# Gather and scatter tables of a routed MoE numbered by partition first

### What is the reference?

```python
x = x + _L0_attn_ref(_layernorm(x, axis=-1), ...)
x = x + _L0_ffn_ref(_layernorm(x, axis=-1), ...)
...
    probs = jax.nn.softmax(logits, axis=-1)
    top_p, top_i = jax.lax.top_k(probs, K)
...
    for e in range(E):
        h = jax.nn.silu(xf @ w1[e] + b1[e]) * (xf @ w2[e] + b2[e])
        y = h @ w3[e] + b3[e]
        out = out + combine[:, e, None] * y
```

### Which lines change?

The row of token tile n, choice k, partition p in both tables is now (p * 2 + k) * 16 + n; it was k * 2048 + n * 128 + p. The table of normalized rows has twice the rows; its rows of choice 1 are filled by a copy of `x`, 1 MB from memory to memory, issued by SyncE ahead of the router and bias loads. The gather's indices have the choice bit cleared. A final load brings both choices of a chunk, so there are four of 512 KB. In both tables the four rows of a chunk that belong to one partition are now one run of 2 KB.

```diff
--- before.py
+++ after.py
@@ -57,7 +57,7 @@
     TO_INTEGER = 1.5 * 2 ** 23
     QUARTERS = 4
 
-    xn2_d = nc.dram_tensor("xn2_rows", (T, C), f32, kind="Internal").ap()
+    xn2_d = nc.dram_tensor("xn2_rows", (K * T, C), f32, kind="Internal").ap()
     z_d = nc.dram_tensor("expert_rows", (K * T, C), f32, kind="Internal").ap()
     bias_d = nc.dram_tensor("bias_rows", (3, 2, E * F), f32, kind="Internal").ap()
 
@@ -155,7 +155,8 @@
         hidT_psum, hh_ready, hl_ready = sem("hidT_psum"), sem("hh_ready"), sem("hl_ready")
         y_psum, y_ready = sem("y_psum"), sem("y_ready")
         y_out = [sem("y_out0"), sem("y_out1")]
-        z_in = [[sem(f"z_in{k}_{c}") for c in range(NC)] for k in range(K)]
+        z_in = [sem(f"z_in{c}") for c in range(NC)]
+        xn2_fill = sem("xn2_fill")
         z2_scaled = sem("z2_scaled")
         gates_ready, mixed, out_ready, out_stored = sem("gates_ready"), sem("mixed"), sem("out_ready"), sem("out_stored")
 
@@ -277,6 +278,8 @@
             load_tokens(3)
             for k in range(RING):
                 load_weights(k)
+            sp.dma_start(xn2_d.rearrange("(p k n) c -> p k (n c)", k=K, n=NT)[:, 1],
+                         x_d.rearrange("(p n) c -> p (n c)", n=NT)).then_inc(xn2_fill, 16)
             sp.dma_start(router[:], router_d).then_inc(router_in, 16)
             sp.dma_start(b_raw[:, 0], b1_d.rearrange("e (q f) -> (e q) f", q=P // E)).then_inc(bias_in, 16)
             sp.dma_start(b_raw[:, 1], b2_d.rearrange("e (q f) -> (e q) f", q=P // E)).then_inc(bias_in, 16)
@@ -304,10 +307,9 @@
             sp.wait_ge(y_out[0], 16 * ((NS + 1) // 2))
             sp.wait_ge(y_out[1], 16 * (NS // 2))
             for c in range(NC):
-                for k in range(K):
-                    sp.dma_start(tiles(zrow[:, k], c),
-                                 z_d[k * T + c * CW:k * T + (c + 1) * CW].rearrange("(n p) c -> p n c", p=P))\
-                      .then_inc(z_in[k][c], 16)
+                sp.dma_start(zrow[:, :, c * CT:(c + 1) * CT],
+                             z_d.rearrange("(p k n) c -> p k n c", k=K, n=NT)[:, :, c * CT:(c + 1) * CT])\
+                  .then_inc(z_in[c], 16)
             for c in range(NC):
                 sp.wait_ge(out_ready, c + 1)
                 sp.dma_start(out_d.rearrange("(n p) c -> p n c", p=P)[:, c * CT:(c + 1) * CT], tiles(xs, c))\
@@ -329,9 +331,9 @@
                             pattern=[[1, P]], channel_multiplier=-1).then_inc(pool_step, 1)
             g.iota(iota_f[:], pattern=[[1, P]], base=0, channel_multiplier=0,
                    allow_small_or_imprecise_dtypes=True).then_inc(pool_step, 1)
-            g.iota(kn_id[:], pattern=[[P, KN]], base=0, channel_multiplier=0,
+            g.iota(kn_id[:], pattern=[[1, KN]], base=1, channel_multiplier=0,
                    allow_small_or_imprecise_dtypes=True).then_inc(pool_step, 1)
-            g.iota(p_id[:], pattern=[[0, 1]], base=1, channel_multiplier=1,
+            g.iota(p_id[:], pattern=[[0, 1]], base=0, channel_multiplier=KN,
                    allow_small_or_imprecise_dtypes=True).then_inc(pool_step, 1)
             pool.wait_ge(pool_step, 10)
             g.memset(spare[:], 0.0).then_inc(pool_step, 1)
@@ -468,6 +470,7 @@
                  .then_inc(y_out[p], 16)
 
             pool.wait_ge(idx_ready, 2)
+            pool.wait_ge(xn2_fill, 16)
             for c in range(NC):
                 pool.wait_ge(xn2_out[c], 16)
             LAG = 5
@@ -579,7 +582,7 @@
                     act.wait_ge(logits_psum, c - 1)
                 a.activation(xn2T[:, c % 2], ps_T2[c % 2][:], ACT.Copy).then_inc(xn2T_ready, 1)
                 act.wait_ge(xn2_ready[c], CT)
-                act.dma_start(xn2_d.rearrange("(n p) c -> p n c", p=P)[:, c * CT:(c + 1) * CT], xn[:, c])\
+                act.dma_start(xn2_d.rearrange("(p k n) c -> p k n c", k=K, n=NT)[:, 0, c * CT:(c + 1) * CT], xn[:, c])\
                    .then_inc(xn2_out[c], 16)
 
 
@@ -726,7 +729,7 @@
 
             act.wait_ge(gates_ready, 1)
             for c in range(NC):
-                act.wait_ge(z_in[1][c], 16)
+                act.wait_ge(z_in[c], 16)
                 for t in range(c * CT, (c + 1) * CT):
                     a.activation(zrow[:, 1, t], zrow[:, 1, t], ACT.Copy, scale=gates[:, 1, t:t + 1])\
                      .then_inc(z2_scaled, 1)
@@ -1024,7 +1027,7 @@
 
             dve.wait_ge(idx_psum, 1)
             step(v.tensor_scalar(id_i[:], ps_L[:, 256:256 + NSP], -1.0, None, ALU.add))
-            v.tensor_scalar(gat_i[:], id_i[:], T - 1, None, ALU.bitwise_and).then_inc(idx_ready, 1)
+            v.tensor_scalar(gat_i[:], id_i[:], K * T - 1 - NT, None, ALU.bitwise_and).then_inc(idx_ready, 1)
             v.tensor_scalar(sca_i[:], id_i[:], 4 * K * T - 1, None, ALU.bitwise_and).then_inc(idx_ready, 1)
 
             dve.wait_ge(exp_ready, 1)
@@ -1088,7 +1091,7 @@
 
             dve.wait_ge(gates_ready, 1)
             for c in range(NC):
-                dve.wait_ge(z_in[0][c], 16)
+                dve.wait_ge(z_in[c], 16)
                 for t in range(c * CT, (c + 1) * CT):
                     v.scalar_tensor_tensor(xs[:, t], zrow[:, 0, t], gates[:, 0, t:t + 1], xs[:, t],
                                            ALU.mult, ALU.add).then_inc(mixed, 1)
```

### What does the profiler show before the change?

One profiled execution on the slowest core, in us unless ns is written; L12 is line 12 of the kernel. 1 busy time (PEld: TensorE's weight loads), 2 busy tenths in 40 slices (PEclk: granted clock), 3 DMA queues, 4 the chain that ended last, 5 costly groups with the idle time before them and its releaser, 6 DMA issues.

```text
span 305.6 us, 4812 instructions
## 1 busy us (share of the span) xinstructions
PE 210.1 (69%) x1118; PEld 157.6 (52%) x1119; DVE 189.4 (62%) x379; ACT 121.1 (40%) x252; POOL 167.7 (55%) x232
## 2 busy tenths in 40 slices
PE   5684759402665004799899898999989988999400
PEld 2232334102545003388777687777777776778300
DVE  3768999999995899155444444444444445444335
ACT  3477736444565122043333333333333333333023
POOL 6086636686636773545665566556655665563400
PEclk9998659855555555899999999999999999999855
DMA  6640000012656100010111101110111011210077
GB/s 167 216 116 1 0 1 3 0 34 69 171 163 183 34 13 2 26 26 28 30 28 34 33 26 34 29 34 23 34 32 33 27 34 31 34 26 11 2 209 205
DMA packets 18950, 16.82 MB, mean 55 GB/s; under 512 B 3950, under 2 KB 14706, under 8 KB 18934
## 3 DMA queue, kind: packets, MB, share of 16 engines
q1 hardware_dynamic: 14332, 10.99, 12.7%
q0 software_dynamic: 2496, 4.66, 5.9%
q10 hardware_dynamic: 2112, 1.05, 1.1%
HBM read 12.40 MB, written 4.75 MB: 56 GB/s over the span
## 4 chain that ended last, share of the span: by engine, by line
PE 43%; DVE 25%; issue 11%; DMA 8%; SPq 4%; ACT 4%; POOL 3%; POOLq 0%; ACTq 0%; DVEq 0%
PE bank L1225 8%; PE bank L1248 7%; PE bank L1228 5%; PE bank L1227 5%; PE bank L1226 5%; PE bank L1236 5%; DMA rows<-xn_rows,gat_now 4%; PE bank L1249 3%; DVE den L814 2%; PE bank L1216 2%; DVE num L819 2%; DVE lo_oh L1016 2%; DMA zrow<-expert_rows 2%; DVE rstd L758 2%; DVE qq L830 2%
## 5 line engine op out<-in xcount | busy, mean ns | idle before, releaser
L1046 DVE TENSOR_TENSOR hid<-silu,bank 128x512 f32<-128x512 f32 x39 | 26.8, 687 | 68.3 <-PE bank L1228 39.0
L465 POOL DMA_INDIRECT expert_rows<-yrow,sca_now x39 | 39.5, 1012 | 34.5 <-POOL sca_now L462 34.5
L454 POOL DMA_INDIRECT rows<-xn_rows,gat_now x39 | 38.8, 995 | 30.8 <-DVE yrow L1056 22.0
L1225 PE MATMUL bank<-w_two,xh 128*128 x78 | 34.6, 444 | 12.0 <-issue 11.9
L1248 PE MATMUL bank<-w_two,hh 128*128 x156 | 41.3, 342 | 1.2 <-DVE yrow L1056 1.2
L698 ACT ACTIVATE silu<-bank 128x512 f32<-128x512 f32 x39 | 23.3, 598 | 46.8 <-PE bank L1228 46.8
L365 POOL TENSOR_TENSOR w_two<-w_raw,w_two 128x512 fp32r<-128x512 f32 x24 | 31.8, 1349 | 14.1 <-ACT w_two L541 14.1
L704 ACT ACTIVATE hh<-bank 128x512 fp32r<-128x512 f32 x39 | 23.3, 598 | 30.0 <-PE bank L1236 30.0
L1050 DVE TENSOR_TENSOR hl<-bank,hh 128x512 fp32r<-128x512 f32 x39 | 27.0, 692 | 12.4 <-ACT hh L704 12.4
L1249 PE MATMUL bank<-w_two,hl 128*128 x156 | 34.6, 222 | 0.0
L1228 PE MATMUL bank<-w_two,xl 128*128 x78 | 30.9, 396 | 0.0
(11 more groups left out here) (152 smaller groups left out, 430.2 us busy)
## 6 DMA issues: line engine op xcount, KB each, us to landing
w_raw<-in_wexp SPq DMA_DIRECT2D x24, 256.0 KB, 2.9
zrow<-expert_rows SPq DMA_DIRECT2D x8, 256.0 KB, 4.8
xs<-in_x SPq DMA_DIRECT2D x4, 256.0 KB, 4.0
xn_rows<-xn ACTq DMA_DIRECT2D x4, 256.0 KB, 2.3
out<-xs SPq DMA_DIRECT2D x4, 256.0 KB, 2.7
rows<-xn_rows,gat_now POOLq DMA_INDIRECT x39, 2.6
expert_rows<-yrow,sca_now POOLq DMA_INDIRECT x39, 2.3
bias<-bias_rows SPq DMA_DIRECT2D x1, 96.0 KB
```

What stands on the lines that cost most here:

```text
L454: g.indirect_dma_start(out=rows[:, p], out_offset=None, in_=xn2_d, in_offset=bass.IndirectOffsetOnAxis(ap=gat_now[:, p:p + 1], axis=0))\
L465: g.indirect_dma_start(out=z_d, out_offset=bass.IndirectOffsetOnAxis(ap=sca_now[:, p:p + 1], axis=0), in_=yrow[:, p], in_offset=None, boun ...
L1046: v.tensor_tensor(hid[:, p], silu[:, p], pe_h2[p][:], ALU.mult).then_inc(hid_ready, 1)
L1225: m.matmul(bank[p][:], xh[:, p], hi, start=True, stop=False)
```

### How long did it take before?

| | before |
|---|---|
| median of 3 runs | 307.84 us (307.25 to 308.24) |
| profiled execution, its own time | 307.39 us |
| its span in the profile | 305.6 us |
| granted TensorE clock, mean | 0.843 |
| busy share PE / DVE / ACT / POOL | 69 / 62 / 40 / 55% |
| data moved by DMA | 16.82 MB in 18950 packets, 14706 of them under 2 KB |
| loads of `expert_rows` | 8 of 256 KB, 4.8 us from issue to landing |
| loads of the biases | 3, 4.3 us from issue to landing |
| stores of the rows (`xn_rows`) | 4 of 256 KB, 2.3 us |

### Faster or slower?

Run time went up by 1.0%.

The changed kernel takes 310.64 us (median of 4 runs, 310.53 to 312.09); the kernel before took 308.04 us on the same chip. That is the median of four runs of which one took 508 us; the other three have a median of 307.84 us, and they alone enter the ratio. The ratio is 1.0104 with a 95% interval of 1.0062 to 1.0146: slower by about 1%, 3.2 us by the ratio and 2.8 us between the medians. The profiled execution has a span of 308.9 us, 3.3 us more than before, at the same mean granted TensorE clock of 0.843.

A forecast was written before the change was run, and what follows sets the result against it. Two stretches were taken to matter: the head, where loads queue on one DMA ring while first projections wait, and the end, where expert rows are read back and mixed. 307.84 + 4.0 - 0.6 = 311.2 us, range 308.9 to 313.6.

The forecast's parts named there:

- The bias load is on the path and has no slack: Head: ScalarE starts the bias copy at 14.38 us, on finishing its weight copies, so any bias load delay delays ScalarE.
- The delay is 4.0 us: Head: 1.05 MB more at 264 GB/s, DMA share 0.90, adds about 4.0 us of queue ahead of the bias loads.
- Nearly all of the delay reaches the end: From the head on: VectorE, GpSimd and ScalarE follow one another, so nearly all of the plus 4.0 us reaches the end.
- The end gains 0.6 us: Final loads and mixing: longer runs, less issue time and both engines starting on a chunk together take off 0.6 us.
- 0.3 us from longer runs: End: long runs alone save perhaps 0.3 us, as 2 KB and 512-byte pieces run at much the same rate per busy share.
- four loads in place of eight: End: four loads save some issue time and let both engines start on a chunk together, within the 0.6 us.
- the new row numbers cost nothing: Row stores to the gather table and new row numbers: off the path or at the same cost.
- The strongest way to the other side: Head: small bias loads share engines with the copy, land in time; 307.2 or 306.6 us; no chance of its own.

### Why was the prediction right in its outcome, and where its steps missed?

The main cause of the slowdown is the copy of 1 MB from memory to memory, which SyncE issues ahead of the router and bias loads and which delays a small load that ScalarE waits for. With the copy issued behind the bias loads, and nothing else changed, the kernel took 308.2 us instead of 310.64, that is 1.0025 times the kernel before instead of 1.0104; with the copy alone added to the kernel before it took 310.54 us against 307.5. The second, smaller cause is at the end, where the first of the four final loads (those that bring the experts' rows back) runs at about 200 GB/s in the new row order.

**The bias load is on the path and has no slack: right.** The prediction read from the chain that ScalarE's copy of the loaded biases (the bias copy) started as soon as ScalarE was free, so that a later bias load delays everything. After the change ScalarE waited 3.17 us for that load and started the bias copy at 16.73 us instead of 14.38. That the copy's place in the queue is what delays the last bias load follows from where that load lands: at 16.7 us behind a copy that lands at 15.9 us, and at 14.3 us again once it was issued 0.6 us ahead of the copy, though the copy's bytes were moving by then. Sharing the engines did not delay it there. The Trainium skill, "DMA: Bandwidth & Descriptors", section "Queues, rings and completion order", says that on each DMA engine the descriptors of one issuing engine's queue are consumed in ring order. The trace agrees for the last bias load, 16.7 us behind the copy's 15.9; the first of the three landed at 15.6 us, so the loads do not finish strictly one after another.

**The delay is 4.0 us: mis-sized.** The step divided 1.05 MB by 264 GB/s, the mean of 5 to 10 us, at a busy share of 0.90. Dividing that rate by the share gives 293 GB/s and 3.6 us, so idle time explains only 0.4 us of the excess. The rest is that the rate was not the same in all busy stretches: the kernel before moved 301 GB/s from 8 to 10 us and 369 GB/s from 10 to 12 us, both at a share of 1.01. At 369 GB/s, 1.05 MB is 2.8 us. The bias copy moved by 2.35 us in the changed kernel's trace and by 3.0 us with the copy alone.

**Nearly all of the delay reaches the end: right.** In the changed kernel's trace the gather indices came 2.3 us later, the last scatter 2.5 us, the first final load 2.55 us, where the bias copy had moved by 2.35. With the copy alone the first final load moved by 3.2 us and the bias copy by 3.0.

**The end gains 0.6 us: wrong in sign.** The step expected 0.3 us from longer runs and the rest from four loads in place of eight, and held that the new row numbers cost nothing. The end lost time: the stretch from the first final load to the end of the span was 15.38 us in the changed kernel's trace and 14.85 us in that of the kernel with the copy behind the biases, which has the same end, against 14.63 before. The step that failed is the new spacing in memory, put at nothing. Until the first final load landed, the engines moved only 193 to 215 GB/s while over 0.9 busy (197 to 227 at 0.87 to 1.01 in the second trace), and both engines started 4.9 us after the issue (4.7), where VectorE had started after 3.1. With the partitions of the scatter table 18 KB apart instead of 16, same loads and same pieces, the rate was 334 to 406 GB/s, the start 4.15 us and the stretch 14.25 us; with the spacing doubled it was 14.27. So without the slow spacing the end would have gained about 0.4 us, near the 0.6 forecast. This is read from one trace of each; the medians of these two (310.08 and 310.13 us) do not show it, as those two kernels also start their first gather 0.4 us later for the longer working of the row numbers.

The reason given for the 0.3 us, that both sizes run at much the same rate per busy share, was wrong too: in full microseconds the 512-byte pieces ran at 300 to 331 GB/s, at shares of 1.11 and more, and the 2 KB pieces at up to 406, at 1.05. Its size came out all the same: with eight final loads kept and 2 KB runs, the stretch was 14.32 us, 0.3 us less than before. That is luck as much as judgement, as that kernel's runs stood 16 KB apart and its first loads went at 272 to 291 GB/s.

That the total came out close is luck in part. The two errors cancel: 4.0 - 0.6 = 3.4 us forecast, 2.55 + 0.75 = 3.3 us in the two traces, the head 1.45 us under its forecast and the end 1.35 us over.

The strongest way to the other side, small loads that share the engines with the copy and land in time, did not happen: the last bias load landed at 16.7 us instead of 14.4.

### What carries over to other kernels?

A transfer that nothing waits for is not free when it stands ahead of a small one that something waits for in the same issuing engine's queue: here its place was worth 2.4 us, and with the same bytes moved later the median was 0.7 us over that of the kernel before. Take a transfer rate from a window in which the DMA share is at 1, and from one that moves the same kind of transfer as the one to be forecast: at a share of 1.01 the head ran at 301 GB/s in one window and at 369 in the next. When rows are renumbered to lengthen runs, look at how far apart the runs of one load come to stand and measure it: the first load, with the same number of pieces of 2 KB, went at about 200 or at 400 GB/s depending on where they lay.

### What did the runs show that was not expected?

- The first of four final loads, of 256 runs of 2 KB, went at 193 to 227 GB/s, in two traces, with the choices 8 KB and the partitions 16 KB apart, at 334 to 406 with 8 and 18 KB, at 311 to 336 with 16 and 32 KB, and at 401 to 403 when contiguous. The later loads of the slow layout, at the same spacing, reached 397 GB/s, so spacing alone does not say it all. What makes the first load slow is not shown.
- The copy to one contiguous megabyte, on the kernel before, took 8.4 us from issue to landing and held up the biases by 3.0 us; the copy to 8 KB runs 16 KB apart took 7.7 us and held them up by 2.35.
